# A state-space and ternary feed-forward layer on eight cores: which engine rounds the feed-forward weights and how far behind the product, the buffers for weights, and the step of the projection tiles

## The chip, the cores and the metric

One Trainium2 chip, all eight of its cores. Each core runs the same program on 2048 of the 16384 tokens with all the weights; the cores exchange nothing. The metric is the device time of the slowest core in microseconds.

## What is computed

The reference takes x of 4 x 4096 tokens with 1024 features and adds two branches to it, both fed by the layer norm of x:

```python
xr = x @ W_in.T + b_in                      # 1024 -> 2 x 2048: xc and res
u = silu(conv3(xc))                         # causal, per channel
dlt, Bm, Cm = split(u @ W_x.T)              # 64, 16, 16
delta = softplus(dlt @ W_dt.T + b_dt)
carry = exp(delta * A) * carry + delta * Bm * u      # 16 states, restarted every 256 tokens
y = sum over the states of carry * Cm
branch 1 = (y * silu(res)) @ W_out.T + b_out
...
scale = 1.0 / clip(mean(abs(w)), 1e-05)
wq = clip(round(w * scale), -1.0, 1.0) / scale       # ternary weights
branch 2 = bitlinear(silu(bitlinear(x, w_gate)) * bitlinear(x, w_up), w_down)   # 1024 -> 4096 -> 1024
```

The activations of branch 2 are rounded to 8 bits before each product.

## The kernel before

**One list of steps.** After a short setup every engine runs through the same list of steps k from -128 to 657, each in its own instruction queue and in program order; semaphores alone tie them together. Steps 0 to 511 hold the scan: 64 steps for each of eight chunks of 256 tokens, each step for 128 channels and four states. In step k, TensorE (PE) forms the input terms of step k + 1 in two halves (`b_product`), VectorE (DVE) runs two scans of 128x512 (L1031), GpSimd (POOL) multiplies by C (`hC`, L1238), ScalarE (ACT) prepares four exponentials `dAb` for step k + 3 (L874), and PE sums `hC` of step k - 4. SyncE (SP) issues all the DMAs, in step order too, and stands still at each one until what it needs is there.

**The rest is hung on the steps by functions at_...(k).** `at_x` and `at_r` place one of 32 projection tiles of the next chunk on each of the steps 4 to 36 of a chunk: PE writes it into one of four rotating PSUM banks `psD`; for an x tile ACT forms the first tap of the convolution (L969, out `cvt`) in the same step and DVE adds the two others (L1082, L1085) one step later and frees the bank; for an r tile ACT reads it (L977) in the same step. The feed-forward of a chunk takes 56 steps from step 185 on.

**Preparation of weights.** W_in is read in 16 blocks of 1 MB ahead of step 0 (`at_wi`): SP loads a block into one of two staging buffers `wif`, DVE casts it into the ring `wring` (L1153), SP stores the bf16 copy. The other weights pass in pieces of 128x1024 float32 (512 KB) through three buffers `wpf`, one piece for each step (`at_prep`): pieces 0 to 15 are W_out (steps 0 to 15), cast by ACT (L1009) and stored; pieces 16 to 111 (steps 16 to 111) are the feed-forward weights, read for their mean absolute value by ACT and DVE in turn (L1013, L1146); pieces 112 to 207 (steps 118 to 213) are the same weights again, to be rounded. POOL multiplies and adds a large constant so that they are rounded (L1261), ACT takes the sign (L1015) into a one-byte copy `wp8` of 128 KB, and SP stores that (L674, `s_w<-guT`).

**Who waits for whom there.** For piece p: SP loads it in step k (L665), once piece p - 3 is finished (`prepared(p - NWP)`). POOL and ACT work on it in step k + 1; ACT waits for POOL and for `wp8_out`, the landing of the store of piece p - 2, since there are two `wp8` buffers, one for even and one for odd pieces. SP stores it in step k + 3. In one step of SP the wait and load of a new piece stand ahead of the store of an older one:

```python
if at_prep(k) is not None:
    p = at_prep(k)
    if p >= NWP:
        sp.wait_ge(*prepared(p - NWP))
    ...
    sp.dma_start(wpf[p % NWP], src).then_inc(wpf_in[p % NWP], 16)
if at_prep(k - 3) is not None:
    p = at_prep(k - 3)
    ...
        sp.wait_ge(*prepared(p))
        sp.dma_start(s_w8..., wp8[p % 2]...).then_inc(wp8_out[p % 2], 16)
```

Of the kernel before, what the change touches and what calls it, by code (L numbers as in the profile page):

```python
# [8 lines left out]
F32 = mybir.dt.float32  # L9
# [20 lines left out]
def build_program(TOK):  # L30
# [33 lines left out]
    def sems(name, n):  # L64
        return [sem("%s%d" % (name, i)) for i in range(n)]
# [194 lines left out]
    wif = [gu[i][:].bitcast(F32) for i in range(2)]  # L260

# [190 lines left out]
    wr_in = sems("wr_in", RW)  # L452
    wif_in = sems("wif_in", 2)
    wi_out = sems("wi_out", RW)
# [78 lines left out]
    with nc.Block() as block:  # L533

        @block.sync
        def _(sp):
# [15 lines left out]
            for k in STEPS:  # L552
# [17 lines left out]
                if at_wi(k) is not None:  # L570
                    q = at_wi(k)
                    if q >= 2:
                        sp.wait_ge(ve_wi, q - 1)
                    sp.dma_start(wif[q % 2].rearrange("part (k c) -> part k c", k=8),
                                 w_inT.ap()[:, q * 256:(q + 1) * 256].rearrange(
                                     "(k part) c -> part k c", k=8)).then_inc(wif_in[q % 2], 16)
                if at_wi(k - 4) is not None:
# [37 lines left out]
                if at_down(k + 1) is not None and at_down(k + 1)[3] == 0 and at_down(k + 1)[0] not in FFN_FIRST:  # L615
                    g, f, m, _ = at_down(k + 1)
                    u = (g * 2 + f) * 2 + m
                    sp.wait_ge(mm_out[u % 2], 16 * (u // 2 + 1))
# [236 lines left out]
        def _(s):  # L855
# [5 lines left out]
            for k in STEPS:  # L861
# [94 lines left out]
                if at_sec(k - 1, 35, 8) is not None:  # L956
                    g, i = at_sec(k - 1, 35, 8)
                    ps, free = tile(("gt", (g, i)))
                    if g >= 1 and i % 4 == 0:
                        s.wait_ge(pe_tile, tile_no["dn", (g - 1, 1, i // 4)] + 1)  # L960
                    o = (i // 4) * INNER + i % 4 * 1024
# [37 lines left out]
                if at_prep(k - 1) is not None and (at_prep(k - 1) % 2 == 0 or not 16 <= at_prep(k - 1) < 112):  # L999
                    p = at_prep(k - 1)  # L1000
                    w = wpf[p % NWP]
                    if p >= 2:
                        s.wait_ge(wp8_out[p % 2], 16 * (p // 2))
                    if p < 112:
                        s.wait_ge(wpf_in[p % NWP], 16 * (p // NWP + 1))
                    else:
                        s.wait_ge(po_prep, p - 111)
                    if p < 16:
                        s.activation(wp8[p % 2], w, AF.Copy, bias=0.0, scale=1.0).then_inc(ac_prep, 1)  # L1009
                    elif p < 112:  # L1010
                        mat, blk, qt = piece(p)
                        a = mat * 32 + blk * 4 + qt
                        s.activation(w, w, AF.Abs, bias=0.0, scale=1.0, accum_out=acc[:, a:a + 1]).then_inc(ac_prep, 1)  # L1013
                    else:
                        s.activation(wp8[p % 2].bitcast(FP8)[:, 0:1024], w, AF.Sign, bias=csts[:, 2:3],  # L1015
                                     scale=1.0, saturate=False).then_inc(ac_prep, 1)

        @block.vector
        def _(v):
# [18 lines left out]
            for k in STEPS:  # L1038
# [25 lines left out]
                if at_dt(k - 2) is not None:  # L1064
# [76 lines left out]
                if at_prep(k - 1) is not None and at_prep(k - 1) % 2 == 1 and 16 <= at_prep(k - 1) < 112:  # L1141
# [3 lines left out]
                    v.wait_ge(wpf_in[p % NWP], 16 * (p // NWP + 1))  # L1145
                    v.reduce_sum(acc[:, a:a + 1], wpf[p % NWP], axis=AXX, apply_absolute_value=True).then_inc(ve_prep, 1)  # L1146
                if at_wi(k) is not None:
                    q = at_wi(k)
                    v.wait_ge(wif_in[q % 2], 16 * (q // 2 + 1))
# [3 lines left out]
                    v.tensor_copy(wring[q % RW][:], wif[q % 2]).then_inc(ve_wi, 1)  # L1153
                if k - LAG - 4 >= 0 and (k - LAG - 4) % 4 == 0 and (k - LAG - 4) // 4 < NQ:
# [186 lines left out]
```

## Time and profile before

| | before |
|---|---|
| median of 2 runs | 2610.06 us (2589.98 to 2630.15) |
| the profiled execution | 2561.53 us |
| its slowest core, first to last instruction | 2560.0 us (all cores: 2531.1 to 2560.0) |
| mean granted clock of TensorE on the cores | 0.860 to 0.869 |
| share of the span: PE, DVE, ACT, POOL | 72%, 70%, 71%, 56% |

The rows below are of the slowest core, core 4. "Busy" is the time in which an engine executes; its waiting is in "idle before", with what ended it. SP executes nothing, so its rows are marked SPq: the time at which it issued a DMA. The time of a DMA "to landing" runs from its issue to the semaphore that tells of its end. All averages over the span mix stages with different limits, so most rows are of one stage.

### The profile page before, as it was taken

The page shows a single profiled execution, that of the slowest core. Times are in us where ns is not written, and L with a number is a line of the kernel's source. Part 1 is how long each engine was busy: PE and PEld are TensorE (multiplying, and loading weights), DVE is VectorE, ACT ScalarE, POOL GpSimd, SP SyncE. Part 2 cuts the span into 40 slices and gives each one's busy share as a digit, 9 for nine tenths or more (in the row PEclk, how much of TensorE's full clock was granted, in tenths as well). Part 3 has the DMA queues.
Part 4 walks back from the last instruction along what each step waited for, and adds up shares of the span by engine and source line. Part 5 has one row for each costly group of instructions (what it writes and reads, how often), then busy time and mean ns, then how long its engine had stood idle before and what let it go on. Part 6 is the DMA issues. An engine that isn't in the chain of part 4 may idle for free.

```text
span 2560.0 us, 46161 instructions; the slowest of 8 cores (2531.1 to 2560.0 us)
## 1 busy us (share of the span) xinstructions
PE 1847.0 (72%) x11276; PEld 1087.6 (42%) x11276; DVE 1781.6 (70%) x2139; ACT 1812.9 (71%) x3404; POOL 1436.6 (56%) x836
## 2 busy tenths in 40 slices
PE   1256656665466547677987888788878979979898
PEld 1134433443233323444554544444454545544444
DVE  3347899879665656657888689758966798983221
ACT  2269997888687878868777798859776886871211
POOL 0025567557866786546765566645864588672101
PEclk9567966886678758999999999999999989989999
DMA  5947756784579567775446734583259217617774
GB/s 132 274 139 238 220 168 218 240 248 133 177 228 277 153 188 231 219 235 182 136 140 172 242 125 120 165 261 123 79 149 295 96 43 242 215 67 222 247 233 150
DMA packets 331699, 474.93 MB, mean 186 GB/s; under 512 B 19699, under 2 KB 245235, under 8 KB 331381
## 3 DMA queue, kind: packets, MB, share of 16 engines
q1 hardware_dynamic: 331446, 471.97, 60.4%
q8 instruction: 108, 1.77, 0.3%
q14 instruction: 145, 1.19, 0.2%
HBM read 425.69 MB, written 46.20 MB: 184 GB/s over the span
## 4 chain that ended last, share of the span: by engine, by line
PE 30%; ACT 21%; issue 15%; DVE 13%; DMA 10%; POOL 7%; SPq 2%; DVEq 1%; ACTq 0%; POOLq 0%
PE psD L840 10%; ACT dAb L874 9%; DVE hbuf L1031 7%; PE psD L730 6%; POOL hC L1238 3%; PE psY L850 3%; PE psDB L710 3%; DMA wring<-s_winT 3%; DMA gu<-w_inT 2%; PE psD L771 2%; PE psD L743 2%; DMA wring<-s_w 2%; ACT L874 1%; PE psD L779 1%; DMA s_w<-guT 1%
## 5 line engine op out<-in xcount | busy, mean ns | idle before, releaser
L1238 POOL TENSOR_TENSOR hC<-hbuf,Cbc 128x1024 bf16<-128x1024 bf16 x512 | 1085.1, 2122 | 722.2 <-DVE hbuf L1031 588.6
L1031 DVE TENSOR_TENSOR_SCAN hbuf<-dAb,psDB 128x512 bf16<-128x512 bf16 x1024 | 1190.8, 1205 | 189.9 <-PE psDB L710 141.4
L874 ACT ACTIVATE dAb<-delta_t,alneg 128x255 bf16<-128x255 bf16 x2048 | 854.9, 494 | 7.4 <-DVE hbuf L1031 4.3
L710 PE MATMUL psDB<-diagB,duT 128*128 128x256 bf16 x2048 | 431.6, 305 | 286.8 <-DVE hbuf L1031 255.6
L840 PE MATMUL psD<-wring,xqf 128*128 128x512 fp8e4 x2048 | 496.8, 391 | 55.4 <-DVE delta_t L1071 18.8
L850 PE MATMUL psY<-hC,eye 128*128 128x256 bf16 x2048 | 357.3, 304 | 54.1 <-DVE gated L1161 54.0
L710 PEld LDWEIGHTS psDB<-diagB,duT 128*128 128x128 bf16 x2048 | 194.5, 105 | 408.1 <-issue 369.9
L840 PEld LDWEIGHTS psD<-wring,xqf 128*128 128x128 bf16 x2048 | 197.6, 100 | 291.1 <-issue 102.4
L850 PEld LDWEIGHTS psY<-hC,eye 128*128 128x128 bf16 x2048 | 215.6, 108 | 155.9 <-issue 79.1
L730 PE MATMUL psD<-wring,guT 128*128 128x512 fp8e4 x1024 | 248.4, 392 | 19.9 <-DMA wring<-s_w 9.9
L771 PE MATMUL psD<-xnsc,wring 128*128 128x258 bf16 x1024 | 166.5, 315 | 102.3 <-DVEq L1088 52.3
L917 ACT ACTIVATE gsb<-psD,fst 128x512 bf16<-128x512 f32 x128 | 84.3, 683 | 144.6 <-PE psD L840 135.3
L969 ACT ACTIVATE cvt<-psD,cbias,cwt 128x256 f32<-128x256 f32 x128 | 71.4, 558 | 161.0 <-PE psD L771 158.5
L1015 ACT ACTIVATE guT<-guT,csts 128x1024 fp8e4<-128x1024 f32 x96 | 109.9, 1145 | 92.5 <-POOL guT L1261 87.4
L1134 DVE SCALAR_TENSOR_TENSOR gu<-psD,fst,gsb 128x512 bf16<-128x512 f32 x128 | 94.2, 736 | 113.8 <-PE psD L840 103.0
L771 PEld LDWEIGHTS psD<-xnsc,wring 128*128 128x128 bf16 x1024 | 109.1, 111 | 150.7 <-issue 122.3
L1082 DVE SCALAR_TENSOR_TENSOR cvt<-psD,cwt,cvt 128x256 f32<-128x256 f32 x128 | 61.2, 478 | 157.6 <-ACT cvt L969 155.5
L779 PE MATMUL psD<-xnsc,wring 128*128 128x256 bf16 x1024 | 151.1, 295 | 22.5 <-ACT gsb L917 14.8
L1227 POOL TENSOR_TENSOR diagB<-eye,btok 128x512 bf16<-128x512 bf16 x64 | 65.1, 1039 | 167.6 <-DVE btok L1096 167.5
L730 PEld LDWEIGHTS psD<-wring,guT 128*128 128x128 bf16 x1024 | 101.0, 100 | 132.9 <-issue 39.4
L743 PE MATMUL psD<-wring,gated 128*128 128x512 bf16 x512 | 132.2, 397 | 24.8 <-DMA wring<-s_woutT 24.5
L1247 POOL TENSOR_SCALAR gq<-gu,fst 128x1024 f16<-128x1024 bf16 x64 | 71.6, 1119 | 128.1 <-DVE fst L1206 121.9
(123 smaller groups left out, 1936.2 us busy)
## 6 DMA issues: line engine op xcount, KB each, us to landing
wring<-s_w SPq DMA_DIRECT2D x256, 512.0 KB, 7.4
guT<-w_ffn SPq DMA_DIRECT2D x192, 512.0 KB, 4.7
wring<-s_woutT SPq DMA_DIRECT2D x128, 512.0 KB, 7.9
wring<-s_winT SPq DMA_DIRECT2D x112, 512.0 KB, 7.0
gu<-w_inT SPq DMA_DIRECT2D x16, 1024.0 KB, 10.0
s_w<-guT SPq DMA_DIRECT2D x96, 128.0 KB, 4.5
xt<-xh SPq DMA_DIRECT2D x16, 512.0 KB, 6.7
s_winT<-wring SPq DMA_DIRECT2D x16, 512.0 KB, 10.7
```

Source lines behind the costliest of these rows:

```text
L710: mm = t.matmul(psDB[(2 * n + h) % 3][:].rearrange("p (n t) -> p n t", n=2)[:, :, tb * 128:(tb + 1) * 128], duT[Q // 2 % RT][:, (Q % 2 * 2 ...
L730: mm = t.matmul(dn_bank[:], guT[:, m * INNER + kb * 128:m * INNER + (kb + 1) * 128], w[:, k8 * 512:(k8 + 1) * 512], start=(kb == 0), stop= ...
L743: mm = t.matmul(out_bank[:], gated[:, o:o + 128], w[:, k4 * 512:(k4 + 1) * 512], start=(kq == 0), stop=(kq == 15))
L771: mm = t.matmul(ps[:, 0:CH2], w[:, k2 * 256:k2 * 256 + 128], xnsc[c % 2][:, k2 * CH2:(k2 + 1) * CH2], start=(k2 == 0), stop=(k2 == 7))
L779: mm = t.matmul(ps[:, 0:CH], w[:, k2 * 256 + 128:k2 * 256 + 256], xnsc[c % 2][:, k2 * CH2 + 2:(k2 + 1) * CH2], start=(k2 == 0), stop=(k2 = ...
L840: mm = t.matmul(ps[:], xqf[:, k2 * CH + m * 128:k2 * CH + (m + 1) * 128], w[:, k2 * 512:(k2 + 1) * 512], start=(k2 == 0), stop=(k2 == 7))
L850: mm = t.matmul(psY[:, 0:CH], eye[:], hC[n % RHC][:, i * CH:(i + 1) * CH], start=(g == 0 and i == 0), stop=(g == 3 and i == 3))
L874: s.activation(dAb[n % RDA][:, i * CH + 1:(i + 1) * CH], delta_t[Q // 2 % RD][:, Q % 2 * CH + 1:(Q % 2 + 1) * CH], AF.Exp, bias=0.0, scale ...
L1015: s.activation(wp8[p % 2].bitcast(FP8)[:, 0:1024], w, AF.Sign, bias=csts[:, 2:3], scale=1.0, saturate=False).then_inc(ac_prep, 1)
L1031: v.tensor_tensor_scan(hbuf[k % RH][:, h * 512:(h + 1) * 512], dAb[k % RDA][:, h * 512:(h + 1) * 512], psDB[(2 * k + h) % 3][:], 0.0, ALU. ...
L1134: v.scalar_tensor_tensor(sl, ps[:], fst[:, 38 + m:39 + m], gsb[m][:], ALU.mult, ALU.mult).then_inc(free, 1)
L1238: g_.tensor_tensor(hC[k % RHC][:], hbuf[k % RH][:], Cbc[u % RUN][:], ALU.mult).then_inc(po_mul, 1)
```

## The change

- NWP goes from 3 to 4: piece p is loaded once piece p - 4 is finished. The buffers `wp8` move out of `guT` into two of the buffers `smt`; the third serves as `wtern`.
- Pieces 112 to 207: POOL's product stays one step behind the load. The rounding to -1, 0, 1 comes two steps after the product. Even pieces are done by ACT as before, odd pieces by DVE in two instructions.
- The store of each piece comes five steps behind its load, where it came three behind. The order of load and store within a step of SP stays.
- `wif` has four buffers where it had two; two of them lie in `guT`.
- ACT reads the x and r tiles one step after PE's step, and DVE works on the x tile two steps after it, where it was one.
- A few waits guard the buffers that are now shared.

```diff
-    NWP = 3
+    NWP = 4
-    wp8 = [guT[:, 6144 + i * 1024:7168 + i * 1024] for i in range(2)]
+    wp8 = [smt[i][:].bitcast(BF16) for i in range(2)]
+    wtern = smt[2][:].bitcast(BF16)
-        return ac_prep, 65 + p - 112
+        return (ve_prep, 49 + (p - 112) // 2) if p % 2 else (ac_prep, 65 + (p - 112) // 2)
 SP:
-                    if q >= 2:
-                        sp.wait_ge(ve_wi, q - 1)
+                    if q >= 4:
+                        sp.wait_ge(ve_wi, q - 3)
-                if at_prep(k - 3) is not None:
-                    p = at_prep(k - 3)
+                if at_prep(k - 5) is not None:
+                    p = at_prep(k - 5)
 ACT:
-                if at_x(k) is not None:
-                    c, q = at_x(k)
+                if at_x(k - 1) is not None:
+                    c, q = at_x(k - 1)
-                if at_r(k) is not None:
-                    c, q = at_r(k)
+                if at_r(k - 1) is not None:
+                    c, q = at_r(k - 1)
+                if at_prep(k - 3) is not None and at_prep(k - 3) >= 112 and at_prep(k - 3) % 2 == 0:
+                    p = at_prep(k - 3)
+                    s.wait_ge(wp8_out[0], 16 * (p // 2))
+                    s.wait_ge(po_prep, p - 111)
+                    s.activation(wp8[0].bitcast(FP8)[:, 0:1024], wpf[p % NWP], AF.Sign, ...
 DVE:
-                if at_x(k - 1) is not None:
-                    c, q = at_x(k - 1)
+                if at_x(k - 2) is not None:
+                    c, q = at_x(k - 2)
+                if at_prep(k - 3) is not None and at_prep(k - 3) >= 112 and at_prep(k - 3) % 2 == 1:
+                    p = at_prep(k - 3)
+                    v.wait_ge(po_prep, p - 111)
+                    v.tensor_scalar(wtern, wpf[p % NWP], -M32, 1.0, ALU.add, ALU.min).then_inc(ve_tern, 1)
+                    v.wait_ge(wp8_out[1], 16 * (p // 2))
+                    v.wait_ge(ve_tern, (p - 112) // 2 + 1)
+                    v.tensor_single_scalar(wp8[1].bitcast(FP8)[:, 0:1024], wtern, -1.0, ALU.max, ...
```

How the instructions stand, with the semaphores they wait for. `ac_prep` and `ve_prep` count the pieces finished on ACT and on DVE, `po_prep` the products, `wp8_out0` and `wp8_out1` the landed stores of even and odd pieces; lines 672, 681, 552 of the changed kernel are 665, 674, 550 of the one before.

SP's queue in the rounding of the feed-forward weights, in the first x tiles of chunk 2, before:

```order
280 L550 DMA wring<-s_winT 128x8x256 [waits pe_wf]
281 L665 DMA guT<-w_ffn 128x1024 [waits ac_prep]
282 L674 DMA s_w<-guT 128x1024 [waits ac_prep]
283 L665 DMA guT<-w_ffn 128x1024 [waits ac_prep]
284 L674 DMA s_w<-guT 128x1024 [waits ac_prep]
285 L550 DMA wring<-s_winT 128x8x256 [waits pe_wf]
```

And the same place now:

```order
281 L552 DMA wring<-s_winT 128x8x256 [waits pe_wf]
282 L672 DMA guT<-w_ffn 128x1024 [waits ac_prep]
283 L681 DMA s_w<-smt 128x1024 [waits ve_prep]
284 L672 DMA guT<-w_ffn 128x1024 [waits ve_prep]
285 L681 DMA s_w<-smt 128x1024 [waits ac_prep]
286 L552 DMA wring<-s_winT 128x8x256 [waits pe_wf]
```

The row order is the same. Before, load and store behind each other wait for the same piece (p - 3 of the load's p, which is the one then stored). Now the load waits for piece p - 4 and the store behind it carries piece p - 5, which the other engine finished one step earlier.

ACT's queue in the same stretch, before, from inside one step to the end of the next:

```order
660 L903 ACTIVATE ubf<-cvt 128x512 [waits ve_conv,po_du,pe_tile]
661 L908 ACTIVATE sres<-sres 128x512 [waits ps_free2,ps_free0]
662 L977 ACTIVATE sres<-psD,bint 128x256 [waits pe_tile,ve_gate]
663 L997 ACTIVATE xq<-xt,csts,lst 128x1024 [waits ve_sx,pe_tile]
664 L1015 ACTIVATE guT<-guT,csts 128x1024 [waits wp8_out0,po_prep]
665 L874 ACTIVATE dAb<-delta_t,alneg 128x255 [waits ve_scan]
666 L874 ACTIVATE dAb<-delta_t,alneg 128x255 x3
667 L927 ACTIVATE xnsc<-xnsc 128x8x2 [waits pe_tile,ac_lt]
668 L931 ACTIVATE xnsc<-psD 128x8x128 [waits pe_tile]
669 L969 ACTIVATE cvt<-psD,cbias,cwt 128x256 [waits ac_lt,pe_tile,ac_u]
670 L1015 ACTIVATE guT<-guT,csts 128x1024 [waits wp8_out1,po_prep]
```

And now, two steps from the same stretch:

```order
675 L881 ACTIVATE dAb<-delta_t,alneg 128x255 [waits ve_scan]
676 L881 ACTIVATE dAb<-delta_t,alneg 128x255 x3
677 L986 ACTIVATE sres<-psD,bint 128x256 [waits pe_tile,ve_gate]
678 L881 ACTIVATE dAb<-delta_t,alneg 128x255 [waits ve_scan,ps_free0]
679 L881 ACTIVATE dAb<-delta_t,alneg 128x255 x3
680 L978 ACTIVATE cvt<-psD,cbias,cwt 128x256 [waits pe_tile,ac_u]
681 L1025 ACTIVATE smt<-guT,csts 128x1024 [waits wp8_out0,po_prep]
```

The sign stood in every step, for even and odd pieces; it now stands in every second one, for even pieces, with the x tile, while the r tile has gone to the steps without a sign.

DVE's queue now, in steps 1 and 2 of such a pair:

```order
680 L1041 SCALAR_TENSOR_TENSOR hbuf<-dAb,psDB 128x512 [waits ac_dA,pe_dbu,po_mul]
681 L1092 SCALAR_TENSOR_TENSOR cvt<-psD,cwt,cvt 128x256 [waits pe_tile,ac_tap]
682 L1095 SCALAR_TENSOR_TENSOR cvt<-psD,cwt,cvt 128x256 [waits ve_tap]
683 L1041 SCALAR_TENSOR_TENSOR hbuf<-dAb,psDB 128x512 [waits ve_conv,ac_dA,pe_dbu]
684 L1161 TENSOR_SCALAR smt<-guT 128x1024 [waits ve_prep,po_prep]
685 L1164 TENSOR_SCALAR smt<-smt 128x1024 [waits wp8_out1,ve_tern]
686 L1180 TENSOR_TENSOR gated<-psY,sres 128x256 [waits pe_sum,ac_res,pe_tile]
687 L1041 SCALAR_TENSOR_TENSOR hbuf<-dAb,psDB 128x512 [waits ac_dA,pe_dbu,po_mul]
```

Rows 684 and 685 are new on DVE (the scans are named SCALAR_TENSOR_TENSOR here); the second waits for the landing of a store, with the scans of the next step queued behind it.

## Rows read from the trace of the kernel before

**Rows 1.** The page: span, and busy time of each engine.
```profile
span 2560.0 us, 46161 instructions; the slowest of 8 cores (2531.1 to 2560.0 us)
...
PE 1847.0 (72%) x11276; PEld 1087.6 (42%) x11276; DVE 1781.6 (70%) x2139; ACT 1812.9 (71%) x3404; POOL 1436.6 (56%) x836
```

**Rows 2.** Engines' busy time in stretches, us from the start; then clock, DMA share, GB/s.
```profile
core 4: us, PE busy (x) PEld busy (x) DVE busy (x) ACT busy (x) POOL busy (x), PEclk, DMA share, GB/s
...
60.00:80.00 20.00, 0.00 (x0) 0.00 (x0) 4.91 (x4) 0.00 (x0) 0.00 (x0) 0.50 1.03 291
...
186.50:252.70 66.20, 41.04 (x260) 27.88 (x260) 47.05 (x58) 60.96 (x112) 36.42 (x19) 0.76 0.79 238
252.70:647.20 394.50, 246.78 (x1525) 154.53 (x1526) 350.01 (x392) 338.32 (x692) 253.23 (x134) 0.75 0.65 201
647.20:1132.70 485.50, 290.96 (x1661) 170.12 (x1659) 295.49 (x342) 382.38 (x662) 337.79 (x222) 0.78 0.73 218
1132.70:2321.00 1188.30, 991.84 (x6370) 590.71 (x6371) 954.08 (x1105) 923.12 (x1776) 771.69 (x428) 0.94 0.51 157
```

**Rows 3.** Stores of W_out's pieces, and their time to landing.
```profile
L670 SPq DMA_DIRECT2D s_woutT<-guT x16: 372/385/1054, 186.5 to 252.7; - x16
...
DMA to landing us min/median/max: 4.4/5.2/6.1
```

**Rows 4.** Stores of the rounded feed-forward pieces, all 96.
```profile
L674 SPq DMA_DIRECT2D s_w<-guT x96: 319/385/1411, 647.2 to 1132.7; - x96
```

**Rows 5.** Waits in the stretch of the rounding: total us, times, longest us.
```profile
ACT guT L1015 <- POOL guT L1261: 77.0, 48, 3.6
DVE cvt L1082 <- ACT cvt L969: 60.3, 25, 6.9
```

**Rows 6.** Groups of instructions: busy us, mean ns of one.
```profile
L1238 POOL TENSOR_TENSOR hC<-hbuf,Cbc 128x1024 bf16<-128x1024 bf16 x512 | 1085.1, 2122 | 722.2 <-DVE hbuf L1031 588.6 <-PE psY L850 125.3 <-issue 0.5
...
L1015 ACT ACTIVATE guT<-guT,csts 128x1024 fp8e4<-128x1024 f32 x96 | 109.9, 1145 | 92.5 <-POOL guT L1261 87.4 <-DMA s_w<-guT 4.4 <-ACT xnsc L931 0.3
...
L1261 POOL TENSOR_SCALAR guT<-guT,swbc 128x1024 f32<-128x1024 f32 x96 | 108.3, 1128 | 1.7 <-DMA guT<-w_ffn 1.7
...
L1009 ACT ACTIVATE guT<-guT 128x1024 bf16<-128x1024 f32 x16 | 16.7, 1046 | 1.5 <-DMA s_woutT<-guT 1.5
```

**Rows 7.** Timeline: a sign on ACT, then SP's load and store.
```profile
744.75 1.15 ACT L1015 ACTIVATE guT<-guT,csts 128x1024 fp8e4<-128x1024 f32 x1 [1.31 <-POOL guT L1261]
...
745.97 0.35 SPq L665 DMA_DIRECT2D guT<-w_ffn  x1
...
746.40 0.39 SPq L674 DMA_DIRECT2D s_w<-guT  x1
```

**Rows 8.** Those stores up to 945 us: ACT's wait for them, and their landing.
```profile
  ACT guT L1015: 2.7, 4
...
DMA to landing us min/median/max: 3.8/4.5/8.8
```

**Rows 9.** The chain of waits at 820 us: start us, us, what.
```profile
819.70 8.84 DMA s_w<-guT
...
828.68 1.16 ACT guT L1015
```

**Rows 10.** The cast 128x1024 on DVE: ns shortest/median/longest.
```profile
L1185 DVE CAST xnb<-xt x16: 683/1348/1917, 36.9 to 1750.0; 128x1024 bf16<-128x1024 f32 x16
```

**Rows 11.** A wait in the stretch of the mean absolute values.
```profile
PE psD L771 <- DMA wring<-s_winT: 10.4, 8, 3.3
```

**Rows 12.** Waits in chunks 4 to 6 of the scan, 1295 to 2106 us.
```profile
ACT cvt L969 <- PE psD L771: 103.2, 33, 9.2
...
DVE cvt L1082 <- ACT cvt L969: 61.6, 35, 6.1
```

**Rows 13.** DMAs by line: KB each, median us from issue to landing.
```profile
out<-smt SPq DMA_DIRECT2D x32, 256.0 KB, 3.7
...
s_crow<-crow SPq DMA_DIRECT2D x8, 8.0 KB, 2.4
```

More of the change, by code:

```diff
@@ L254, in build_program @@
     swbc = salloc(mstk, "swbc", [128, 6], F32)
-    NWP = 3
+    NWP = 4
     wpf = [guT[:, i * 2048:(i + 1) * 2048].bitcast(F32) for i in range(NWP)]
-    wp8 = [guT[:, 6144 + i * 1024:7168 + i * 1024] for i in range(2)]
-    wif = [gu[i][:].bitcast(F32) for i in range(2)]
+    wp8 = [smt[i][:].bitcast(BF16) for i in range(2)]
+    wtern = smt[2][:].bitcast(BF16)
+    wif = [gu[0][:].bitcast(F32), gu[1][:].bitcast(F32), guT[:, 0:4096].bitcast(F32), guT[:, 4096:8192].bitcast(F32)]
     def at_dt(k):
@@ L486, in build_program @@
     ve_prep = sem("ve_prep")
+    ve_tern = sem("ve_tern")
     ve_wi = sem("ve_wi")
@@ L571, in _ @@
                     q = at_wi(k)
-                    if q >= 2:
-                        sp.wait_ge(ve_wi, q - 1)
-                    sp.dma_start(wif[q % 2].rearrange("part (k c) -> part k c", k=8),
+                    if q >= 4:
+                        sp.wait_ge(ve_wi, q - 3)
+                    sp.dma_start(wif[q % 4].rearrange("part (k c) -> part k c", k=8),
                                  w_inT.ap()[:, q * 256:(q + 1) * 256].rearrange(
-                                     "(k part) c -> part k c", k=8)).then_inc(wif_in[q % 2], 16)
+                                     "(k part) c -> part k c", k=8)).then_inc(wif_in[q % 4], 16)
                 if at_wi(k - 4) is not None:
@@ L617, in _ @@
                     u = (g * 2 + f) * 2 + m
+                    if u == 0:
+                        sp.wait_ge(wp8_out[0], 16 * 104)
+                        sp.wait_ge(wp8_out[1], 16 * 104)
                     sp.wait_ge(mm_out[u % 2], 16 * (u // 2 + 1))
@@ L657, in _ @@
                     p = at_prep(k)
+                    if p == 0:
+                        sp.wait_ge(ve_wi, 16)
                     if p >= NWP:
@@ L960, in _ @@
                         s.wait_ge(pe_tile, tile_no["dn", (g - 1, 1, i // 4)] + 1)
+                    if g == 0 and i == 0:
+                        s.wait_ge(ve_prep, 96)
                     o = (i // 4) * INNER + i % 4 * 1024
@@ L998, in _ @@
                                  scale=lst[i % 2][:, 20:21]).then_inc(ac_xq, 1)
-                if at_prep(k - 1) is not None and (at_prep(k - 1) % 2 == 0 or not 16 <= at_prep(k - 1) < 112):
+                if at_prep(k - 1) is not None and at_prep(k - 1) < 112:
                     p = at_prep(k - 1)
                     w = wpf[p % NWP]
-                    if p >= 2:
-                        s.wait_ge(wp8_out[p % 2], 16 * (p // 2))
-                    if p < 112:
+                    if p < 16:
+                        if p >= 2:
+                            s.wait_ge(wp8_out[p % 2], 16 * (p // 2))
                         s.wait_ge(wpf_in[p % NWP], 16 * (p // NWP + 1))
-                    else:
-                        s.wait_ge(po_prep, p - 111)
-                    if p < 16:
                         s.activation(wp8[p % 2], w, AF.Copy, bias=0.0, scale=1.0).then_inc(ac_prep, 1)
-                    elif p < 112:
+                    elif p % 2 == 0:
                         mat, blk, qt = piece(p)
                         a = mat * 32 + blk * 4 + qt
+                        s.wait_ge(wpf_in[p % NWP], 16 * (p // NWP + 1))
                         s.activation(w, w, AF.Abs, bias=0.0, scale=1.0, accum_out=acc[:, a:a + 1]).then_inc(ac_prep, 1)
-                    else:
-                        s.activation(wp8[p % 2].bitcast(FP8)[:, 0:1024], w, AF.Sign, bias=csts[:, 2:3],
-                                     scale=1.0, saturate=False).then_inc(ac_prep, 1)
+                if at_prep(k - 3) is not None and at_prep(k - 3) >= 112 and at_prep(k - 3) % 2 == 0:
+                    p = at_prep(k - 3)
+                    s.wait_ge(wp8_out[0], 16 * (p // 2))
+                    s.wait_ge(po_prep, p - 111)
+                    s.activation(wp8[0].bitcast(FP8)[:, 0:1024], wpf[p % NWP], AF.Sign, bias=csts[:, 2:3],
+                                 scale=1.0, saturate=False).then_inc(ac_prep, 1)
         @block.vector
@@ L1146, in _ @@
                     v.reduce_sum(acc[:, a:a + 1], wpf[p % NWP], axis=AXX, apply_absolute_value=True).then_inc(ve_prep, 1)
+                if at_prep(k - 3) is not None and at_prep(k - 3) >= 112 and at_prep(k - 3) % 2 == 1:
+                    p = at_prep(k - 3)
+                    v.wait_ge(ve_prep, 48 + (p - 112) // 2)
+                    v.wait_ge(po_prep, p - 111)
+                    v.tensor_scalar(wtern, wpf[p % NWP], -M32, 1.0, ALU.add, ALU.min).then_inc(ve_tern, 1)
+                    v.wait_ge(wp8_out[1], 16 * (p // 2))
+                    v.wait_ge(ve_tern, (p - 112) // 2 + 1)
+                    v.tensor_single_scalar(wp8[1].bitcast(FP8)[:, 0:1024], wtern, -1.0, ALU.max,
+                                           saturate=False).then_inc(ve_prep, 1)
                 if at_wi(k) is not None:
                     q = at_wi(k)
-                    v.wait_ge(wif_in[q % 2], 16 * (q // 2 + 1))
+                    v.wait_ge(wif_in[q % 4], 16 * (q // 4 + 1))
                     if q >= RW:
```

4 lines of the change are left out of this document (2 added, 2 removed).

## The prediction

> **What bounds the kernel now.** First the page [rows 1]: PE, DVE and ACT are all busy for about 70% of the span and POOL for 56%. No engine is full, so the time is set by waits around the in-order step list, and an edit is worth what the waits of its own stretch are worth. I therefore cut the span at places given by the stores, since one store goes out in each step of a preparation. The first store of W_out's pieces is at 186.5 us, the sixteenth at 252.7 [rows 2, 3]: 66.2 us for 15 steps, 4.4 us a step. The 96 stores of the rounded pieces run from 647.2 to 1132.7 us [rows 2, 4]: 485.5 us for 95 steps, **5.11 us a step**. Between these two stretches lie the mean absolute values, 394.5 us for some 103 steps, 3.8 us a step. The rounding is thus the slow stretch. In it ACT waits 77.0 us for POOL's product [rows 5], because the sign stands in the same step as the product, and DVE waits 60.3 us for ACT's tap, which stands behind those signs. DVE is busy for 295 of 485 us, ACT for 382, POOL for 338 [rows 2]. That is what the change aims at: 48 signs leave ACT (48 x 1.145 = 55 us, [rows 6]) and the wait for POOL gets two steps of slack.
>
> **The wait that the change makes.** A piece may only be rounded when the store of the piece two before it has landed (two buffers `wp8`). Before, store p - 2 waits for nothing but its own sign: SP's load beside it waits for that same sign. So two stores are under way, and the loop sign, SP, landing, sign spans two steps. For piece p now: it is loaded in step p + 6 and rounded in step p + 9 of its engine, and it needs store p - 2, which SP issues in that same step p + 9, five behind its load. But in that step SP first waits to load piece p + 3, and that load needs piece p - 1 (four buffers `wpf`). So the store of p - 2 leaves only when p - 1 is rounded, and p is rounded only when that store has landed. Even and odd pieces now hang on each other, although they have a buffer each: **one round trip of a store in every step**. The links, each from a row:
>
> - Rounded piece to store issued: the sign of 744.75 ends at 745.90, the load goes out at 745.97 and the store at 746.40 [rows 7]: 0.50 us.
> - Issue to landing: 128 KB behind a load of 512 KB, least 3.8, median 4.5, most 8.8 us [rows 8]. The tail pulls the mean up; I take 4.8.
> - Landing to the next rounding: a store of 819.70 lands 8.84 later, at 828.54, and the sign starts at 828.68 [rows 9]: 0.14 us.
> - The rounding: 1.145 us on ACT [rows 6]. On DVE only the second instruction lies behind the landing, the first is hidden in the wait. No row shows it; the nearest is a cast of 128x1024, 0.68 us at best, 1.35 in the median, 1.92 at most [rows 10]. I take 0.7, since POOL will be idle by then: its hC (2.12) and product (1.13, [rows 6]) of two steps are some 6.5 of 12.7 us and start soon after the scans. ACT and DVE take turns: mean 0.92.
>
> The sum is 0.50 + 4.8 + 0.14 + 0.92 = **6.4 us a step**. Neither ACT nor DVE can leave the step before, so the scans go at that pace; the cover that hid the store's landing, one whole extra step, is gone. Work in the shadow of it costs nothing: two steps give ACT 12.7 us for some 6 us of other work, and DVE the same for two pairs of scans, an x tile and the first rounding instruction. 95 x 6.4 = 605 against 485.5: **+120 us**. Both ends: 3.8 for the landing gives 5.4 us a step, 509 us, +24; a landing of 5.5 and the slow cast (0.50 + 5.5 + 0.14 + 1.53 = 7.7) gives 729, +243. I stay near the medians.
>
> On DVE's instruction a rule bears. The cast took 0.68 us alone and up to 1.92 in the main loop [rows 10]. The Trainium skill, SBUF — State Buffer, section "Who interferes with whom", says that a VectorE copy, cast or tensor_scalar in a two-port mode and a GpSimd instruction block each other fully. The trace agrees as far as the spread of that cast goes. By that rule, with POOL busy in half of the cases, the second instruction would cost 0.6 us more on average, 0.3 a step, some +30 us; my 0.7 holds if POOL has finished.
>
> **W_out's pieces.** The same lag of five and the same order of load and store hold for pieces 0 to 15, all on ACT: cast 1.05 [rows 6] + 0.50 + landing 5.2 [rows 3] + 0.14 = 6.9 us a step against 4.4. Fifteen steps: 103.5 against 66.2, +37. ACT computes `dAb` three steps ahead, so DVE feels it late; I take off 7: **+30 us** (between +15, at a landing of 4.4 and with a larger lead, and +40). Nothing gives it back: ACT is busy for 61.0 of 66.2 us there [rows 2].
>
> **Mean absolute values.** A fourth buffer lets SP run one more step ahead, so x weights are asked for a step earlier; PE waits 10.4 us for them in this stretch [rows 11]. With the tile shift below: **-10 us** (0 to -20).
>
> **Input weights.** Four staging buffers instead of two. From 60 us on the DMA engines are already full, share 1.03, 291 GB/s [rows 2]; a third load in flight finds no bandwidth. **-2 us** (0 to -5). SP's stores of the copies wait for the casts anyway.
>
> **Projection tiles one step on.** In chunks 4 to 6 ACT waits 103.2 us for PE's x tile in its own step, and DVE 61.6 us for ACT's tap behind it [rows 12]. The shift removes ACT's wait. DVE's lag behind ACT stays one step, so its wait shrinks only as far as ACT was late by PE. Against it: an x tile's PSUM bank is freed a step later. By the placement of tiles in the four banks, 24 of 128 x banks are wanted by PE in a step before the one in which DVE frees them (none before), nine of them in the first feed-forward group. PE then waits for a scan and the taps of DVE's next step. PE is busy for 992 of 1188 us after the rounding [rows 2], so about half of DVE's gain is eaten: **-5 us** (+30 to -60). In the rounding the store loop hides the tiles, except in its last 28 steps, where feed-forward, output and x tiles meet; late tiles there add to it: **+8 us** (0 to +25).
>
> **Sum.** +120 + 30 - 10 - 2 - 5 + 8 = +141 us on the profiled execution's 2561.5, i.e. 2703. The median of the runs shown is 2610.06, 48.5 above that execution; the terms are landings and steps, so I add them unscaled: 2751, said as **2750 us**. A measurement of this kernel can tell about 2%, 52 us, from no change.
>
> **The rivals.**
> 1. *The loop is short.* If the lighter traffic of longer steps brings landings to 3.8 us, the rounding takes 509 us (+24), W_out's cost +18, and the gains stay: 2610 + 24 + 18 - 17 = 2635, within 2%. For it: 3.8 is the least of the rows. Against: half of the stores took 4.5 or more [rows 8].
> 2. *The loop doesn't bind, and the change does what it says: faster.* It decides at a landing below 5.11 - 0.50 - 0.14 - 0.92 = 3.55 us. The nearest rows for such landings are other DMAs, 3.7 us for 256 KB of output and 2.4 for 8 KB [rows 13], which have no 512 KB load just ahead. Then the rounding would run at about the pace of the mean values, 3.8, with feed-forward steps on top: 390 us instead of 485, and 2610 - 95 - 17 = 2500. The Trainium skill, DMA: Bandwidth & Descriptors, section "Anatomy of one DMA", puts a DMA issued by GpSimd at 2.0 us and its bytes at 436 GB/s, which gives an estimate of 2.3 us for this store; the row of these, issued by SyncE, has 4.5 [rows 8].
> 3. *Slower still.* DVE's instruction is caught by POOL (1.9), landings rise to 5.2 and the freed banks come late: 0.50 + 5.2 + 0.14 + 1.53 = 7.4 us a step, 700 us, +215, with +37 and +25: about 2875.
>
> **Chances.** Forecast 0.70 (2670 to 2800), rival 1 0.12, rival 2 0.06, rival 3 0.12. The range takes in most of 1 and part of 3: 2655 to 2840. Faster 0.06, same 0.10, slower 0.84.
>
> **What the profile after would show.** The stores of rounded pieces spaced by 6.4 us, first to last some 605 us; signs on ACT and the second instruction on DVE idle before them until "DMA s_w<-smt", with two to four us each; ACT's wait for POOL's product gone; the chain of waits in that stretch made of stores; W_out's stores 6.9 us apart; the end of the loads of W_in moved by at most a few us. I am wrong if the stores stand 5 us apart or less, or if the step waits for ACT's or PE's own work there.

## The result, and the profile after

The changed kernel took 2664.53 us in the median of 11 runs, the one before 2578.67 us in the median of 10. In some executions the cores of a die have a lower granted clock; ratios leave those out, which gives **1.0305** here, with a 95% interval of 1.0243 to 1.0367, slower, and for two experiments below too little was left for a ratio.

The page of the profiled execution: span, busy time (us, share, instructions), and the costliest parts of its chain of waits.

```profile
span 2645.9 us, 46258 instructions; the slowest of 8 cores (2617.7 to 2645.9 us)
PE 1855.5 (70%) x11276; PEld 1094.7 (41%) x11276; DVE 1856.9 (70%) x2235; ACT 1764.6 (67%) x3356; POOL 1455.9 (55%) x836
DMA s_w<-smt 15%; PE psD L847 9%; DVE hbuf L1041 6%; ACT dAb L881 5%; PE psD L737 5%; DMA wring<-s_w 3%; PE psY L857 3%; PE psDB L717 3%; DMA s_woutT<-smt 2%; SPq L552 2%; ACT smt L1025 2%; DMA s_mm<-xrel 2%; DVE smt L1164 2%; SPq L672 2%; PE psD L778 1%
```

Against [rows 1], ACT did 48 us less work and DVE 75 us more, and the span is 86 us longer. First in the chain stands the store of the rounded pieces. The four stretches cut at the stores answer to those of [rows 2]:

```profile
core 5: us, PE busy (x) PEld busy (x) DVE busy (x) ACT busy (x) POOL busy (x), PEclk, DMA share, GB/s
187.80:281.00 93.20, 45.16 (x270) 31.39 (x268) 48.02 (x60) 61.58 (x112) 35.51 (x18) 0.72 0.60 166
281.00:667.00 386.00, 245.11 (x1516) 155.63 (x1516) 351.96 (x393) 341.19 (x701) 257.08 (x137) 0.75 0.69 205
667.00:1253.90 586.90, 320.55 (x1694) 183.47 (x1694) 369.91 (x439) 335.57 (x618) 355.33 (x219) 0.72 0.62 181
1253.90:2407.30 1153.40, 971.59 (x6328) 581.74 (x6329) 950.41 (x1102) 915.02 (x1756) 767.54 (x426) 0.95 0.53 160
```

W_out grew from 66.2 to 93.2 us and the rounding from 485.5 to 586.9, 6.18 us a step. What follows fell from 1188.3 to 1153.4. In the rounding PE's granted clock fell too, from 0.78 to 0.72, and its busy time rose from 291 to 321 us, but PE has little part in the chain there (below). The waits of the rounding, where [rows 5] had ACT waiting for POOL and DVE for ACT (total us, times, longest us):

```profile
ACT smt L1025 <- DMA s_w<-smt: 218.1, 45, 9.3
DVE smt L1164 <- DMA s_w<-smt: 182.5, 44, 8.7
```

Both engines that round wait for the landing of a store, in 89 of 96 steps, 400 us in all. The two waits take turns, and the chain joins them. Here it is over two steps (start us, us, what):

```profile
942.69 1.05 DVE smt L1164
...
943.81 0.33 SPq L672
...
944.23 3.96 DMA s_w<-smt
...
948.34 1.16 ACT smt L1025
...
949.56 0.33 SPq L672
...
949.98 4.04 DMA s_w<-smt
...
954.19 0.91 DVE smt L1164
```

DVE finishes an odd piece, SP loads, SP stores the even piece that ACT had finished long before, its landing lets ACT round the next even piece, and only then does SP get to the store of the odd one. Over the whole rounding, 66.1% of the chain is that DMA; PE's largest part is 2.5%. The landings, of the feed-forward pieces up to 1050 us and then of W_out's (min/median/max us), with the wait for the latter:

```profile
DMA to landing us min/median/max: 3.7/4.1/7.5
```

```profile
  ACT smt L1015: 30.6, 13
...
DMA to landing us min/median/max: 4.3/4.6/5.9
```

They are a little shorter than in [rows 3, 8] (5.2 and 4.5), at a DMA share of 0.60 to 0.62 where it was 0.79 and 0.73. In chunks 4 to 6, ACT's wait of 103.2 us for PE's x tile and DVE's of 61.6 behind it [rows 12] have shrunk to 21.7 and 7.8. Against that, DVE's scans wait 91.5 us for PE's input terms (54.7 before):

```profile
DVE hbuf L1041 <- PE psDB L717: 91.5, 69, 6.3
...
ACT cvt L978 <- PE psD L778: 21.7, 10, 3.5
...
DVE cvt L1092 <- ACT cvt L978: 7.8, 5, 2.6
```

### The profile page after: what moved, and what is told of

Same layout as the page of the kernel before. It is cut to its first block, busy times and chain, and to the rows that moved or that the text cites. A ratio compares the mean times of both kernels' runs of the same rounds, so it can differ in the third digit from the quotient of the medians.

```text
span 2645.9 us, 46258 instructions; the slowest of 8 cores (2617.7 to 2645.9 us)
## 1 busy us (share of the span) xinstructions
PE 1855.5 (70%) x11276; PEld 1094.7 (41%) x11276; DVE 1856.9 (70%) x2235; ACT 1764.6 (67%) x3356; POOL 1455.9 (55%) x836
## 4 chain that ended last, share of the span: by engine, by line
PE 25%; DMA 24%; DVE 14%; ACT 14%; issue 12%; SPq 7%; POOL 3%; DVEq 1%; ACTq 0%; POOLq 0%
DMA s_w<-smt 15%; PE psD L847 9%; DVE hbuf L1041 6%; ACT dAb L881 5%; PE psD L737 5%; DMA wring<-s_w 3%; PE psY L857 3%; PE psDB L717 3%; DMA s_woutT<-smt 2%; SPq L552 2%; ACT smt L1025 2%; DMA s_mm<-xrel 2%; DVE smt L1164 2%; SPq L672 2%; PE psD L778 1%
## 5 line engine op out<-in xcount | busy, mean ns | idle before, releaser
L857 PE MATMUL psY<-hC,eye 128*128 128x256 bf16 x2048 | 366.2, 310 | 166.0 <-DVE gated L1180 165.9
L778 PE MATMUL psD<-xnsc,wring 128*128 128x258 bf16 x1024 | 157.3, 303 | 124.0 <-DVEq L1098 70.8
L1025 ACT ACTIVATE smt<-guT,csts 128x1024 fp8e4<-128x1024 f32 x48 | 55.1, 1148 | 223.0 <-DMA s_w<-smt 218.1
L778 PEld LDWEIGHTS psD<-xnsc,wring 128*128 128x128 bf16 x1024 | 105.7, 107 | 170.2 <-issue 144.4
L1164 DVE TENSOR_SCALAR smt<-smt 128x1024 fp8e4<-128x1024 bf16 x48 | 45.2, 941 | 182.9 <-DMA s_w<-smt 182.5
L786 PE MATMUL psD<-xnsc,wring 128*128 128x256 bf16 x1024 | 160.7, 308 | 10.0 <-DVE xrel L1073 4.4
L786 PEld LDWEIGHTS psD<-xnsc,wring 128*128 128x128 bf16 x1024 | 110.4, 110 | 46.8 <-issue 16.8
```

What stands on the lines that cost most here:

```text
L778: mm = t.matmul(ps[:, 0:CH2], w[:, k2 * 256:k2 * 256 + 128], xnsc[c % 2][:, k2 * CH2:(k2 + 1) * CH2], start=(k2 == 0), stop=(k2 == 7))
L786: mm = t.matmul(ps[:, 0:CH], w[:, k2 * 256 + 128:k2 * 256 + 256], xnsc[c % 2][:, k2 * CH2 + 2:(k2 + 1) * CH2], start=(k2 == 0), stop=(k2 = ...
L857: mm = t.matmul(psY[:, 0:CH], eye[:], hC[n % RHC][:, i * CH:(i + 1) * CH], start=(g == 0 and i == 0), stop=(g == 3 and i == 3))
L1025: s.activation(wp8[0].bitcast(FP8)[:, 0:1024], wpf[p % NWP], AF.Sign, bias=csts[:, 2:3], scale=1.0, saturate=False).then_inc(ac_prep, 1)
L1164: v.tensor_single_scalar(wp8[1].bitcast(FP8)[:, 0:1024], wtern, -1.0, ALU.max, saturate=False).then_inc(ve_prep, 1)
```

## The experiments

All times of stretches below are of the slowest core of the profiled execution, between the first scans of the steps named (the last stretch ends with the last scan); "landing" is the mean of the 96 stores. The diffs are against the changed kernel, with "..." where lines are left out.

| kernel | span | 0-16 | 16-112 | 121-217 | 217-512 | store spacing | landing | ratio to before (95%) |
|---|---|---|---|---|---|---|---|---|
| before | 2560.0 | 64.8 | 371.6 | 501.7 | 1176.0 | 5.11 | 4.85 | 1 |
| changed | 2645.9 | 84.1 | 367.6 | 596.9 | 1153.3 | 6.18 | 4.59 | 1.0305 |
| lag4 | 2504.9 | 63.3 | 363.3 | 492.1 | 1146.0 | 5.14 | 5.52 | 0.9791 (0.9756-0.9825) |
| store_first | 2523.1 | 65.7 | 360.7 | 508.2 | 1144.9 | 5.31 | 6.39 | 0.9848 (0.9817-0.9880) |
| wait_store_load | 2532.4 | 74.4 | 363.7 | 504.6 | 1149.0 | 5.21 | 3.25 | 0.9901 (0.9868-0.9935) |
| shift_only | 2547.4 | 67.0 | 367.4 | 525.3 | 1142.4 | 5.37 | 4.71 | none |
| x_early | 2509.6 | 62.5 | 359.2 | 487.1 | 1157.6 | 5.09 | 5.37 | 0.9841 (0.9794-0.9889) |
| one_behind | 2578.4 | 61.3 | 361.2 | 567.2 | 1144.9 | 5.85 | 5.13 | 1.0111 (1.0074-1.0149) |
| all_act | 2459.8 | 60.9 | 361.3 | 449.1 | 1145.3 | 4.68 | 5.80 | **0.9603** (0.9570-0.9635) |
| no_shift | 2677.6 | 85.3 | 370.8 | 599.3 | 1178.8 | 6.20 | 4.42 | 1.0509 (1.0469-1.0549) |
| all_act_x | 2472.4 | 65.5 | 362.5 | 450.0 | 1152.9 | 4.69 | 5.54 | 0.9622 (0.9559-0.9686) |
| act_reduce | 2467.3 | 60.5 | 361.8 | 460.2 | 1141.5 | 4.77 | 5.37 | 0.9637 (0.9584-0.9689) |
| act_cast | 2492.1 | 63.0 | 361.5 | 477.3 | 1146.4 | 4.94 | 5.01 | 0.9702 (0.9656-0.9748) |

By a margin of 2%, all_act is faster than before and no_shift is slower. store_first, wait_store_load and one_behind count as the same, though their intervals leave out 1. lag4 and x_early lie too near the margin to say, and lag4 and all_act_x rest on two executions each, act_reduce and act_cast on three.

### Is it the loop through SP? (lag4, store_first, wait_store_load)

**lag4** stores each piece one step earlier. Load and store of a step then wait for the same piece again, and the loop spans two steps.

```diff
-                if at_prep(k - 5) is not None:
-                    p = at_prep(k - 5)
+                if at_prep(k - 4) is not None:
+                    p = at_prep(k - 4)
```

> The changed kernel with the store of a piece four steps behind its load where it is five; nothing else differs. Theory of the store loop: the load that SP waits for and the store behind it then hang on the same piece again, so a landing is needed only every second step on each parity. The rounding falls from 6.2 us a step to 4.0 to 4.8 (about 380 to 460 us between first and last store instead of 587), W_out's pieces from 6.2 to about 4.3 us a step, and the whole kernel to about 2440 to 2510 us, 0.95 to 0.98 of the kernel before. Rival, the two new instructions on VectorE: they stay, so the time stays near the changed kernel's, 1.03. Rival, the banks held longer by the tile shift: stays too, 1.03.

**store_first** keeps the lag of five but puts the store's block ahead of the load's in SP's step.

> The changed kernel with the lag of five, but within SP's step the store stands ahead of the wait and load of the new piece. Theory of the store loop: the cross link is the load's wait, so this breaks the loop as well, with the store lag kept: rounding 4.0 to 4.8 us a step, total within 20 us of the kernel with lag four. If instead the lag of five itself costs (buffers held longer), it stays near 1.03 while lag four gains. Rivals on VectorE or the banks: 1.03.

**wait_store_load** keeps the loop whole and shortens one link: SP waits for the load's piece, then stores, then loads.

```diff
+                if at_prep(k) is not None and at_prep(k) >= NWP:
+                    sp.wait_ge(*prepared(at_prep(k) - NWP))
                 if at_prep(k - 5) is not None:
                     ... the store ...
+                if at_prep(k) is not None:
+                    ... the load, without that wait ...
```

> The changed kernel with the lag of five; SP still waits for the newer piece first, but then issues the store and only after it the load of 512 KB. The loop stays as it is, one landing for each step, but the load no longer stands between the wait and the store. Theory of the loop with the load's share in the landing: 0.43 us of issue go, and the landing falls from 4.1 us towards the 2.4 to 3.5 us of the last stores, which have no load ahead: 6.2 becomes about 5.2 us a step, 495 us between first and last store, total about 2540 us, 0.99 of before. If the landing does not depend on the load ahead, only the issue goes: 5.75 us a step, total about 2600, 1.014. Rival without a loop: unchanged, 1.03.

Breaking the loop in two unlike ways took 105 and 89 us out of the rounding and 21 and 18 out of W_out. The stores landed later in both than in the changed kernel (5.52 and 6.39 us against 4.59), so what went is the loop and not a slow store. In the third kernel the loop stands, and the store, no longer 0.42 us behind a load of 512 KB, lands sooner. Its landings up to 950 us:

```profile
  ACT smt L1025: 74.3, 27
  DVE smt L1164: 42.8, 19
...
DMA to landing us min/median/max: 1.9/2.5/6.7
```

The steps came to 5.21 us and the ratio to 0.990, as that theory expected. The loop is thus the cause of the loss, and its price falls with the landing, though not one for one: the issue and the landing gave back some 0.4 + 1.3 us, the step only 0.97. A rounding waited for a landing in 63 of 96 steps, where it was 89, and DVE's second instruction took 1.44 us in the mean (0.94 in the changed kernel). One expectation missed: with the loop gone the rounding should have run at 4.0 to 4.8 us a step, and it ran at 5.14 in lag4 and 5.31 in store_first, against 5.11 before. Something else holds it there.

### What holds lag4 at 5.1 us? (x_early, all_act, all_act_x, act_reduce, act_cast)

Two theories stood: x weights that arrive too late in SP's order, and DVE's two rounding instructions. Both of the latter are slow in lag4, the second above all (busy us, mean ns):

```profile
L1164 DVE TENSOR_SCALAR smt<-smt 128x1024 fp8e4<-128x1024 bf16 x48 | 86.6, 1805 | 8.0 <-DMA s_w<-smt 3.1
...
L1161 DVE TENSOR_SCALAR smt<-guT 128x1024 bf16<-128x1024 f32 x48 | 53.1, 1106 | 1.5 <-POOL guT L1280 1.5
```

The timeline shows when. The first instruction at 699.72 began ahead of POOL's hC and kept to 0.67 us. The second began 0.42 us behind hC, both times, and ended 0.55 us after hC had ended:

```profile
699.72 0.67 DVE L1161 TENSOR_SCALAR smt<-guT 128x1024 bf16<-128x1024 f32 x1
700.07 2.29 POOL L1257 TENSOR_TENSOR hC<-hbuf,Cbc 128x1024 bf16<-128x1024 bf16 x1 [0.42 <-DVE hbuf L1041]
...
700.49 2.42 DVE L1164 TENSOR_SCALAR smt<-smt 128x1024 fp8e4<-128x1024 bf16 x1
...
709.50 2.29 POOL L1257 TENSOR_TENSOR hC<-hbuf,Cbc 128x1024 bf16<-128x1024 bf16 x1 [0.41 <-DVE hbuf L1041]
...
709.92 2.42 DVE L1164 TENSOR_SCALAR smt<-smt 128x1024 fp8e4<-128x1024 bf16 x1
```

In the changed kernel the same instruction took 0.695 us in the median and 0.941 in the mean, over 1.2 in 11 of 48 cases: it starts when a store lands, and POOL is mostly done by then.

**x_early** is lag4 with the x weights loaded one step earlier (`at_x(k + 1)` in SP's part for `at_x(k)`).

> The kernel with lag four, and SP asks for the weights of an x tile one step earlier in its order. Question: lag four broke the store loop (total 0.979), but its rounding still takes 488 us, as before the change. Theory: what sets that stretch now is that SP stands at the newest piece and so asks for x weights too late; TensorE waits 41 us for them there. Then this gives 30 to 50 us: rounding 440 to 460 us, total about 0.962 to 0.968 of before. Rival, VectorE's two instructions (2.9 us a pair, held by GpSimd's hC): rounding stays at 480 or more, total 0.976 to 0.982.

**all_act** is lag4 with every piece rounded by ACT, still two steps behind the product. The buffer and the landing that ACT waits for go by the parity of the piece.

```diff
-        return (ve_prep, 49 + (p - 112) // 2) if p % 2 else (ac_prep, 65 + (p - 112) // 2)
+        return ac_prep, 65 + p - 112
 ACT:
-                if at_prep(k - 3) is not None and at_prep(k - 3) >= 112 and at_prep(k - 3) % 2 == 0:
+                if at_prep(k - 3) is not None and at_prep(k - 3) >= 112:
                     ...
-                    s.wait_ge(wp8_out[0], 16 * (p // 2))
+                    s.wait_ge(wp8_out[p % 2], 16 * (p // 2))
                     ...
 DVE:
                     ...
-                    v.tensor_scalar(wtern, wpf[p % NWP], -M32, 1.0, ALU.add, ALU.min)...
                     ...
-                    v.tensor_single_scalar(wp8[1]..., wtern, -1.0, ALU.max, ...)
```

> The kernel with lag four, but ScalarE rounds odd pieces too (one sign of 1.15 us), and VectorE's two instructions are gone. If VectorE's instructions held by GpSimd set the rounding, it falls by 40 us or more, total about 0.96. If the late x weights set it, it changes by less than 15 us, total 0.974 to 0.985; ScalarE has 1.15 us more in every second step.

**all_act_x** joins the two edits.

> Lag four, all rounding on ScalarE, and SP asks for x weights one step earlier. With VectorE's instructions gone, TensorE waits 50 us for x weights in the rounding. Theory: only now are they what ends last there, so the same edit that gave nothing with VectorE's instructions in place gives 15 to 40 us: total 0.945 to 0.955 of before. Rival, the DMA engines are full or the weights wait for ring slots: no gain, 0.958 to 0.964.

PE's wait for x weights in the rounding, in lag4 (633 to 1122 us) and in x_early (633 to 1116):

```profile
PE psD L778 <- DMA wring<-s_winT: 41.2, 18, 5.5
```

```profile
PE psD L778 <- DMA wring<-s_winT: 0.6, 1, 0.6
```

The edit did what it was meant to do, yet x_early gained nothing (0.9841 against 0.9791 for lag4). Nor did all_act_x over all_act (0.9622 against 0.9603), where the wait fell from 49.3 to 5.7 us. Late x weights are not the cause; the wait for W_out's weights rose by 14 and 11 us meanwhile. all_act took 43 us out of the rounding and gave the best time, **0.9603**: DVE's instructions held it. What holds all_act at 4.68 us a step is open. Whether DVE's two instructions cost by their own length or by POOL's hold on them was left to two kernels that do all the rounding on ACT and give DVE two idle instructions in the old place. Their results are not used.

**act_reduce** has two reductions of a 128x1024 float32 tile there, **act_cast** two casts of it. Both are shown against all_act.

```diff
+                    v.reduce_sum(acc[:, a:a + 1], bob[:], ...)         # act_reduce
+                    v.reduce_sum(acc[:, 48 + a:49 + a], bob[:], ...)
+                    if a: v.wait_ge(ve_tern, 2 * a)                    # act_cast
+                    v.tensor_copy(wtern, bob[:]).then_inc(ve_tern, 1)
+                    v.wait_ge(ve_tern, 2 * a + 1)
+                    v.tensor_copy(wtern, bob[:]).then_inc(ve_tern, 1)
```

> The kernel with all rounding on ScalarE, with two idle reductions of 128x1024 float32 on VectorE put where its two rounding instructions stood (1.2 us each by the trace, 2.4 a pair, their results go to columns that nobody reads). Theory of VectorE's time: 48 pairs of 2.4 us cost about 2.4 / 2.9 of what the two rounding instructions cost (43 us): 30 to 40 us, total 0.972 to 0.976. Theory of the shared port (VectorE's instruction held by GpSimd's): these are not held, they cost less per us: under 25 us, total below 0.970.

> The same with two casts of 128x1024 from float32 to bfloat16 on VectorE instead of the reductions (0.68 us each when GpSimd is idle, 1.4 a pair; their result is not used). Theory of VectorE's time: less than the reductions cost, 15 to 25 us, total 0.966 to 0.970, each cast near 0.7 us. Theory of the shared port: the casts take 1.1 to 2.4 us since hC runs beside them, and cost as much as or more than the reductions: 0.972 to 0.98.

Groups of act_reduce, then of act_cast (busy us, mean ns):

```profile
L1158 DVE TENSOR_REDUCE acc<-bob 128x1 f32<-128x1024 f32 x48 | 58.0, 1208 | 0.0
L1157 DVE TENSOR_REDUCE acc<-bob 128x1 f32<-128x1024 f32 x48 | 57.4, 1196 | 0.0
```

```profile
L1160 DVE CAST smt<-bob 128x1024 bf16<-128x1024 f32 x48 | 90.3, 1881 | 4.9
L1158 DVE CAST smt<-bob 128x1024 bf16<-128x1024 f32 x48 | 49.5, 1030 | 0.0
```

The reductions keep to 1.2 us and cost 11 us in the rounding. The casts, 0.68 us when left alone [rows 10], took 1.03 and 1.88 and cost 28; the real pair, 1.11 and 1.81, cost 43. These are slowest cores, and in all_act alone the eight cores spread from 434 to 451 us. By the means of all eight (442.0, 456.9, 478.6 and 486.9 us) the three cost 15, 37 and 45. So DVE's share is dear for two reasons: its work, and its overlap with POOL. The overlap costs both sides: the casts' total is 24 us above that of the reductions (139.8 against 115.4), and POOL's product took 1.29 us in the mean beside the casts, 1.13 beside the reductions. The last 8 to 15 us, from the casts to the real pair, are not DVE's time, which is the same (139.7). They may go with what the pair waits for and with ACT's and DVE's turns; no run parts them.

The Trainium skill, SBUF — State Buffer, section "Who interferes with whom", says that `copy`, `cast` and `tensor_scalar` in a two-port mode block GpSimd and are blocked by it for a whole instruction, and that `tensor_reduce` on trn2 never contends; act_cast and act_reduce agree, with 1.88 and 1.20 us.

### Is the lag of two steps worth its place? (one_behind)

This is lag4 with the rounding one step behind the product (`at_prep(k - 2)` in ACT's and DVE's parts).

> The kernel with lag four and the rounding one step behind the product instead of two, so that SP's wait for piece p - 4 is one step older and all that stands behind it in SP's queue, x weights among it, goes out earlier. Theory of late weights: 20 to 50 us less in the rounding, total 0.960 to 0.972. Rival, rounding nearer to the product makes ScalarE wait for GpSimd as in the kernel before: no gain, 0.978 to 0.985. Rival, VectorE's instructions: 0.976 to 0.982.

Its ratio was 1.0111, and the rounding took 567 us. Its waits there, from 620 to 1130 us:

```profile
ACT smt L1025 <- POOL guT L1280: 138.2, 40, 7.9
...
DVE smt L1161 <- POOL guT L1280: 46.6, 35, 3.0
```

With the tiles one step on and one step of slack, the product comes too late; with two steps, in lag4, ACT waits 20.7 us for it. DVE's first instruction took longer as well, 1.91 us in the mean against 1.11 in lag4. The lag that the change introduces is worth 75 us of rounding (567.2 to 492.1); how much of it is the late product and how much the longer instruction, no run shows.

### The tile shift (shift_only, no_shift)

**shift_only** is the kernel before with the shift alone; **no_shift** is the changed kernel with the shift undone, as shown here.

```diff
-                if at_x(k - 1) is not None:      # ACT; at_r(k - 1) likewise
+                if at_x(k) is not None:
-                if at_x(k - 2) is not None:      # DVE
+                if at_x(k - 1) is not None:
```

> The kernel before with only the tile shift: ScalarE reads x and r tiles one step later, VectorE works on x tiles two steps after TensorE. By the difference of the two traces after step 256 (19 us less) and in the steps ahead of the rounding: 0.985 to 0.995 of before, some 10 to 40 us less. Rival, the banks held longer cost more than they give: 1.005 to 1.02, with more idle time of TensorE until VectorE frees a bank.

> The changed kernel without the tile shift (lag five, store loop in place). Theory: the loop sets the rounding, 6.1 to 6.3 us a step as in the changed kernel, within 10 us in that stretch; after step 256 the 19 to 28 us that the shift gave are lost. Total 1.035 to 1.045. If the shift itself slows the rounding through the banks, it is faster than the changed kernel: below 1.025.

In steps 217 to 512 the shift gives 33.5 us in the one pair (1176.0 to 1142.4) and 25.5 in the other (1178.8 to 1153.3). Undone, it costs 2% of the total, 1.0509 against 1.0305, a little more than expected. In the rounding the two pairs differ: beside the store loop it changes nothing (599.3 and 596.9), without the loop and without the two-step lag it costs 23.6 us (501.7 to 525.3). There ACT waits longer for POOL than in [rows 5], and DVE for ACT:

```profile
ACT guT L1015 <- POOL guT L1261: 129.6, 51, 10.4
...
DVE cvt L1082 <- ACT cvt L969: 72.4, 15, 7.2
```

For the whole of shift_only there is no ratio; its fastest execution, 2546.39 us, is 5 us below the fastest of before on that chip (2551.86), less than the 10 to 40 that were expected. Why POOL is later there stays open.

### Does the order of load and store still matter? (all_act_wsl)

This is all_act with SP's order of wait_store_load.

> Lag four, all rounding on ScalarE, and in SP's step the order wait, store, load. The store lands earlier (3.3 us on average in the earlier kernel with this order, 5.8 now), but with lag four nothing should hang on a landing: within 10 us of the kernel without it, 0.956 to 0.964. If landings still bind, 20 us or more less.

No ratio came of it. Its fastest execution, 2454.26 us, is 1 us from that of all_act, 2453.28. In cores 0 to 3 of the profiled executions the rounding took 439.9 us in the mean against 445.3 for all_act, though the landings fell from 5.57 to 4.01 us. So little or nothing hung on the landing there, but it rests on one profile each, from two chips.

## Why the prediction went wrong in its size

The direction and the mechanism held; the size did not. 2664.5 us is inside the range, but only 10 above its lower end, and it is 85 below the forecast. Of these, 31 are the base, a matter of luck and not of reasoning: the two runs shown had a median of 2610.06, ten runs 2578.67. The other 55 are the terms, here by the scans of the profiled executions:

| term | forecast | measured |
|---|---|---|
| input weights | -2 | -1.7 |
| W_out's pieces | +30 | +19.3 |
| mean absolute values | -10 | -4.0 |
| rounding, with late tiles | +120 + 8 | +95.2 |
| tiles one step on, after step 217 | -5 | -22.7 |
| sum, with -0.3 in the tail | +141 | +86 |

- **Rounding: the step that failed is the landing I took, 4.8 us, and with it the 6.4 us a step.** Store to store, as it was forecast, the rounding grew by 101 us, not 120. The median of before's stores was 4.5 and I went up for the tail. In the changed kernel the median was 4.1 and the mean of all 96 was 4.59, which is 20 us less in 95 steps. The links by what was measured: 0.50 + 4.59 + 0.14 + 1.04 (the mean of 1.148 and 0.941) = 6.27, where the forecast had 6.36 before rounding, and the stores stood 6.18 apart; 7 of the 96 roundings did not wait for a landing. Rival 1 had the direction of this, not the size: its landing was 3.8. Whether lighter traffic shortened the landings, as it says, is not shown. The DMA share went from 0.73 to 0.62 and the mean landing from 4.85 to 4.59, but lag4, at 0.72, has 5.52.
- **Late tiles, +8:** they did not show. Without the shift the rounding is as long (599.3).
- **DVE's second instruction, 0.7:** right in the median, 0.695, and 0.25 short in the mean. That took back 11 of the 20 us. The blocking that I set aside was small here because the loop had slowed everything; in lag4 the mean was 1.81.
- **W_out, +30:** again the landing, 5.2 taken and 4.6 measured, which gives 6.3 us a step; the stores stood 6.21 apart, not 6.9.
- **Tiles one step on, -5:** the other step that failed, mis-sized most in proportion. DVE's wait behind ACT fell by 61.6 - 7.8 = 54 us in chunks 4 to 6. New waits of DVE for PE's input terms took back 91.5 - 54.7 = 37 there. That leaves 17; the scans of these chunks gained 18, and 22.7 from step 217 on. I had let the freed PSUM banks cost nearly all of it. PE did wait 25 us there for banks that DVE frees late (0.4 before), but its waits for DVE's other work fell from 49 to 25.
- **Mean absolute values, -10:** -4.0 came, inside the range given for it (0 to -20).
- **Input weights:** the DMA engines are as full from 60 to 100 us as they were from 60 to 80 (291 GB/s in [rows 2]), so more loads in flight bring next to nothing, 1.7 us:

```profile
60.00:100.00 40.00, 0.77 (x4) 0.58 (x5) 9.63 (x10) 0.00 (x0) 0.00 (x0) 0.50 1.01 293
```

Rival 2, that the change is faster as it stands, fell. Its point of decision, a landing below 3.55 us, was not tested by itself: in wait_store_load the mean was 3.25, but the issue ahead of the store was shorter too, and the rounding took 504.6 us, where it was 501.7 before. Rival 3 fell: landings did not rise, and DVE's instruction was held in 11 of its 48 cases.

## What to carry to other kernels

When a lag is lengthened to give an engine slack, follow each buffer through the in-order queue that frees it: a store behind a load's wait can tie two buffers into one loop, and one step less of lag (or the store ahead of the load) undid it here for 5% of the time. Size such a loop by the landing at its own pace, which was 4.6 us here, against 4.9 before and 5.5 in lag4, and give both ends. Before work goes to VectorE beside a busy GpSimd, price it by the rows in which the two overlap, not by its shortest duration; leaving it on ScalarE was worth another 2%.

## What was not expected of the hardware

- A store of 128 KB lands in 4.1 us (median) when SP issues it 0.42 us behind a load of 512 KB, and in 2.5 us (least 1.9) when the load follows it, although the DMA engines were then busier (the rounding of wait_store_load has a share of 0.72, against 0.62). The Trainium skill, DMA: Bandwidth & Descriptors, section "Anatomy of one DMA", gives 2.0 us and the bytes at 436 GB/s for a DMA issued by GpSimd, an estimate of 2.3 us; the trace agrees with it within 0.2 us for the store that has no load just ahead, although SyncE issued it. These are medians up to 1050 and 950 us; over all 96 stores they are 4.1 and 2.7.
- A tensor_scalar of 128x1024 from bf16 to fp8 takes 0.694 us at its shortest and up to 2.43 in lag4. In the two cases shown it took 2.42 when it started just behind GpSimd's hC, which took 2.29 there and 2.12 in the median. POOL's product pays too: in lag4 1.126 us in the median, but up to 1.642 and 1.290 in the mean, against a mean of 1.128 in all_act, where DVE rounds nothing.
